# A graph attention layer with a routed expert FFN: setup work of the first steps moved, the first tile table made from 20 graphs, and tile 0 prepared inside the graph loop

### Which function is being tuned?

```python
def gnn(x, adj, W, a):
    h = x @ W                                        # 128 -> 128
    e = leaky_relu(h @ a[:128] + (h @ a[128:]).T, 0.2)
    return softmax(where(adj > 0, e, -9e15), axis=2) @ h

def ffn(x, Wg, bg, W1, b1, W2, b2):                  # 8 experts, 128 -> 512 -> 128
    logits = x @ Wg + bg
    top_w, top_i = top_k(logits, 2); top_w = softmax(top_w)
    return sum over the 2 experts of top_w * (gelu(x @ W1[e] + b1[e]) @ W2[e] + b2[e])

x = x + gnn(layernorm(x), adj, W, a)
x = x + ffn(layernorm(x), Wg, bg, W1, b1, W2, b2)
```

### What does the change do?

- First steps: W^T is copied by ScalarE ahead of the roots of the layer norm; the gate weights and the transposed biases are made on TensorE in step 2 and taken by VectorE in step 3, in bank 6, and the projection no longer waits for them. The transpose of graph 0 no longer waits for the projection's weights. VectorE takes the projection ahead of graphs 4 and 5's statistics.
- The high part of W1 is made by GpSimd and no longer by ScalarE in steps 1 to 8. Expert weights are loaded two experts in a step.
- GA goes from 24 to 20 and NA from 16 to 13, so the second table covers 19 tiles and 7 half tiles.
- Tile 0 is normed in step G+3, turned, copied and split in step G+4 of the graph loop; its first layer starts with chunks 0 and 1 before tile 1 is turned. ScalarE's GELU table is loaded right behind the loop. The second table is made in two parts for each tile.
- SyncE loads tile 0 before the weights and closes each region one tile earlier.

```diff
-GA = 24
-NA = 16
+GA = 20
+NA = 13
@@ SyncE
+                load_tile(j)
                 if j < 2:
                     load_w1(sp, j, experts[j])
-                load_tile(j)
-                if j < 2:
-                    load_w2(sp, j, experts[j])
-                if on(j, RING, E):
-                    close_region(j - RING)
+                if 1 <= j < 3:
+                    load_w2(sp, j - 1, experts[j - 1])
+                if on(j, RING - 1, E):
+                    close_region(j - RING + 1)
@@ GpSimd, weights_lo(e)
                 pool.wait_ge(weights_in[e], 32)
+                pool.tensor_copy(W1hl[:, e, 0, :], W1s[:, w]).then_inc(s["w1_hi"], 1)
                 pool.tensor_copy(W2hl[:, o, 0, :], W2s[:, o, :]).then_inc(s["w2_hi"], 1)
@@ TensorE
-            pe.wait_ge(s["small_in"], 64)
-            nc.tensor.matmul(bank[3][:, D:D + E], centre[:], Wg_sb[:], start=True, stop=True)
-            nc.tensor.transpose(bank[2][:, 0:E * C], b1_rows[:], ident[0:E * C, 0:E * C])
-            nc.tensor.transpose(bank[2][:, E * C:E * C + E], b2_rows[:], ident[0:E, 0:E]).then_inc(s["bias_ps"], 1)
             pe.wait_ge(s["wt_sb"], 1)
             nc.tensor.matmul(bank[1][:, 0:2], WT[:], a_sb[:], start=True, stop=True).then_inc(s["wa_ps"], 1)
-            pe.wait_ge(s["wrep_ready"], 2)
-            pe.wait_ge(s["bias_sb"], 1)
-            pe.wait_ge(s["wa_sb"], 3)
+
+            def gate_and_biases():
...
             def project(g, b):
+                if g == 0:
+                    pe.wait_ge(s["wrep_ready"], 2)
+                    pe.wait_ge(s["wa_sb"], 2)
...
+                if i == G + 4:
+                    turn_x(0)
...
+                if i == 2:
+                    gate_and_biases()
...
-            for j in range(SLOTS + 3):
+            for j in range(1, SLOTS + 3):
+                if j == 1:
+                    up(0, range(0, 2))
                 if on(j, 0, SLOTS):
                     turn_x(j)
                 if on(j, 1, SLOTS):
-                    up(j - 1)
+                    up(j - 1, range(2, C) if j == 1 else range(C))
@@ ScalarE
-            roots1(0)
             act.wait_ge(s["wt_ps"], 1)
             nc.scalar.activation(WT[:], bank[0][:, 0:P], ACT.Copy).then_inc(s["wt_sb"], 1)
+            roots1(0)
             for i in range(G + LAST):
-                if i + 3 < E:
-                    load_weights(i + 3)
+                for e in range(2 * i + 3, min(2 * i + 5, E)):
+                    load_weights(e)
...
-                if 1 <= i <= E:
-                    split_weights(i - 1)
                 if pair_on(i, 5):
                     copy_x1(i - 5)
+                if i == G + 3:
+                    x_norm(0)
+                if i == G + 4:
+                    x_high(0)
...
+            nc.scalar.preload_act_table_set("gelu_and_others")
             act.wait_ge(s["tab_ready"], 2)
             act.wait_ge(s["bias_sb"], 1)
...
-            x_norm(0)
             for j in range(SLOTS + 3):
...
-                if on(j, 0, SLOTS):
+                if j == 1:
+                    gelu(0, experts[0], range(0, 2))
+                if 0 < j < SLOTS:
                     x_high(j)
                 if on(j, 1, SLOTS):
-                    gelu(j - 1, experts[j - 1])
+                    gelu(j - 1, experts[j - 1], range(2, C) if j == 1 else range(C))
@@ VectorE
             take_constants()
+            take_projection()
             for step in range(3):
                 newton_1(0, step)
+            make_mask(0, 0)
             for g in range(B1, AHEAD):
...
-            make_mask(0, 0)
-            take_projection()
             for i in range(G + LAST):
...
+                if i == 3:
+                    take_small()
...
+                if i == G + 4:
+                    x_low(0)
...
             for j in range(SLOTS + 3):
-                if j < 11:
-                    second_table(j)
-                if on(j, 0, SLOTS):
+                for n in range(2 * j, min(2 * j + 2, 11)):
+                    second_table(n)
+                if 0 < j < SLOTS:
                     x_low(j)
```

More of the change, by code:

```diff
@@ L61 @@
     slots_ready base_ready base_init
-    w1_hi w2_hi w1_lo w2_lo
+    w1_hi w2_hi w1_lo w2_lo wgc_ready
     ends_ready table_step tab_ready pads_done
@@ L257, in read_experts @@
         def read_experts(eng, experts, i):
-            if i % 8 == 0 and i < SLOTS:
-                n = min(8, SLOTS - i)
+            if i in (0, 8) or (i >= NA and (i - NA) % 8 == 0 and i < SLOTS):
+                n = min(8, (NA if i < NA else SLOTS) - i)
                 _, values = nc.values_load_multi_w_load_instructions(
@@ L476, in _ @@
             nc.tensor.matmul(bank[3][:, 0:D], centre[:], Wsb[:], start=True, stop=True)
-            pe.wait_ge(s["small_in"], 64)
-            nc.tensor.matmul(bank[3][:, D:D + E], centre[:], Wg_sb[:], start=True, stop=True)
-            nc.tensor.transpose(bank[2][:, 0:E * C], b1_rows[:], ident[0:E * C, 0:E * C])
-            nc.tensor.transpose(bank[2][:, E * C:E * C + E], b2_rows[:], ident[0:E, 0:E]).then_inc(s["bias_ps"], 1)
             pe.wait_ge(s["wt_sb"], 1)
             nc.tensor.matmul(bank[1][:, 0:2], WT[:], a_sb[:], start=True, stop=True).then_inc(s["wa_ps"], 1)
-            pe.wait_ge(s["wrep_ready"], 2)
-            pe.wait_ge(s["bias_sb"], 1)
-            pe.wait_ge(s["wa_sb"], 3)
+            def gate_and_biases():
+                pe.wait_ge(s["small_in"], 64)
+                nc.tensor.matmul(bank[6][:, 0:E], centre[:], Wg_sb[:], start=True, stop=True)
+                nc.tensor.transpose(bank[6][:, E:E + E * C], b1_rows[:], ident[0:E * C, 0:E * C])
+                nc.tensor.transpose(bank[6][:, E + E * C:E + E * C + E], b2_rows[:], ident[0:E, 0:E]
+                                    ).then_inc(s["bias_ps"], 1)
             def transpose_x(g):
@@ L545, in gate @@
             def gate(g):
+                if g == 0:
+                    pe.wait_ge(s["wgc_ready"], 1)
+                    pe.wait_ge(s["bias_sb"], 1)
                 ready2(pe, "x1_t_sb", g)
@@ L564, in count, with turn_x @@
                 m.then_inc(s["count_ps"], 2)
+            def turn_x(i):
+                b = i % RING
+                ready(pe, "xt_normed", i)
+                freed(pe, "xt_lo", i)
+                for q in range(quarters(i)):
+                    m = nc.tensor.transpose(bank[i % 2][:, q * P:(q + 1) * P], xt[:, b, q, 0:D], ident[:])
+                m.then_inc(s["xt_ps"], 1)
             for i in range(G + LAST):
@@ L580, in _, with up @@
                     project(i, i % 2)
+                if i == 2:
+                    gate_and_biases()
                 if on(i, 2, G):
                     attend(i - 2, (i - 2) % 2)
[L585 to L593, removed]
+            def up(i, chunks=range(C)):
                 b, n = i % 2, quarters(i) * P
@@ L596, in up @@
                 pe.wait_ge(w1_in[b], i // 2 * 16 + 16)
-                for c in range(C):
+                for c in chunks:
                     hi, lo = [W1now[:, b, k, c * P:(c + 1) * P] for k in range(2)]
@@ L708, in gate_exp, with x_norm, x_high @@
                 nc.scalar.activation(X[:, g * T:g * T + T2, GAP_EXP], gap[:, 0, :], ACT.Exp).then_inc(s["gap_exp"], 2)
[L710 to L713, removed]
-            roots1(0)
+            def x_norm(i):
+                b = i % RING
+                act.wait_ge(tile_in[b], i // RING * 16 + 16)
+                for q in range(quarters(i)):
+                    m = nc.scalar.activation(xt[:, b, q, 0:D], xt[:, b, q, 0:D], ACT.Identity,
+                                             bias=xt[:, b, q, SHIFT:SHIFT + 1], scale=xt[:, b, q, RSTD:RSTD + 1])
+                m.then_inc(s["xt_normed"], 1)
+            def x_high(i):
+                ready(act, "xt_ps", i)
+                if i >= 2:
+                    act.wait_ge(s["up_ps"], (i - 1) * C)
+                n = quarters(i) * P
+                nc.scalar.activation(xTh[:, i % 2, 0:n], bank[i % 2][:, 0:n], ACT.Copy).then_inc(s["xt_hi"], 1)
             act.wait_ge(s["wt_ps"], 1)
             nc.scalar.activation(WT[:], bank[0][:, 0:P], ACT.Copy).then_inc(s["wt_sb"], 1)
+            roots1(0)
             for i in range(G + LAST):
-                if i + 3 < E:
-                    load_weights(i + 3)
+                for e in range(2 * i + 3, min(2 * i + 5, E)):
+                    load_weights(e)
                 if on(i, 2, G):
@@ L741, in _, with gelu @@
                     copy_h(i, i % 2)
+            nc.scalar.preload_act_table_set("gelu_and_others")
             act.wait_ge(s["tab_ready"], 2)
             act.wait_ge(s["bias_sb"], 1)
-            def x_norm(i):
-                b = i % RING
-                act.wait_ge(tile_in[b], i // RING * 16 + 16)
-                for q in range(quarters(i)):
-                    m = nc.scalar.activation(xt[:, b, q, 0:D], xt[:, b, q, 0:D], ACT.Identity,
```

(24 more changed lines are left out.)

### What did one profiled run look like?

How to read it: one execution, slowest core, us unless ns; L and a number is a source line. 1 busy time by engine, 2 the same in 40 slices (tenths; PEclk the granted TensorE clock), 3 DMA queues, 4 the chain that set the end, 5 groups by cost and what they waited for, 6 DMA issues and landing times.

```text
span 476.9 us, 9405 instructions
## 1 busy us (share of the span) xinstructions
PE 382.1 (80%) x2270; PEld 321.5 (67%) x2270; DVE 378.5 (79%) x1451; ACT 325.9 (68%) x723; POOL 320.1 (67%) x324
## 2 busy tenths in 40 slices
PE   1778889989998972579999999999999999992000
PEld 0556768877887762468888888888888888992000
DVE  4378998889898887189999888888888888882582
ACT  1387778878877851578888888889888887781000
POOL 3165577777777777787777777778777777777000
PEclk9998999999999996589999999999999999998555
DMA  8662245445443993949989777766677656870899
GB/s 231 217 178 68 67 123 134 145 132 147 134 133 110 163 142 100 327 145 304 317 292 299 266 262 245 249 246 247 238 253 257 237 215 237 305 311 26 358 396 301
DMA packets 66437, 102.01 MB, mean 214 GB/s; under 512 B 8685, under 2 KB 46105, under 8 KB 65360
## 3 DMA queue, kind: packets, MB, share of 16 engines
q1 hardware_dynamic: 33392, 37.03, 27.7%
q10 hardware_dynamic: 24352, 47.19, 26.3%
q0 software_dynamic: 8640, 17.19, 11.5%
HBM read 35.00 MB, written 26.40 MB: 129 GB/s over the span
## 4 chain that ended last, share of the span: by engine, by line
POOL 39%; issue 28%; PE 10%; DVE 8%; DMA 6%; ACT 5%; POOLq 1%; ACTq 1%; SPq 1%; DVEq 0%
POOL expert_out L461 25%; POOL routed_rows L445 13%; DMA W2hl<-expert_out 4%; PE bank L533 3%; PE bank L511 3%; DMA X<-in_x_dram 2%; ACT relu_sb L688 2%; PE bank L524 2%; DVE relu_sb L909 1%; ACT pT L704 1%; DVE nmax L916 1%; ACT h_sb L679 1%; PE bank L551 1%; PE bank L501 1%; SPq L380 1%
## 5 line engine op out<-in xcount | busy, mean ns | idle before, releaser
L461 POOL DMA_INDIRECT expert_out<-Wstage,out_row x142 | 165.0, 1162 | 47.4 <-issue 47.4
L445 POOL DMA_INDIRECT routed_rows<-X,slot x128 | 126.4, 988 | 38.9 <-issue 37.4
L767 ACT ACTIVATE Wstage<-bank,bT 128x512 f32<-128x512 f32 (+1 forms) x156 | 96.9, 649 | 2.3 <-PE bank L602 1.6
L1280 DVE TENSOR_TENSOR gTl<-Wstage,gTh 128x1024 fp32r<-128x1024 f32 (+1 forms) x78 | 88.2, 1130 | 2.7
L1278 DVE CAST gTh<-Wstage 128x1024 fp32r<-128x1024 f32 (+1 forms) x78 | 55.2, 708 | 11.9 <-ACT Wstage L767 11.4
L750 ACT ACTIVATE Wstage<-Wstage 128x128 f32<-128x128 f32 x142 | 58.8, 486 | 6.1 <-DMA Wstage<-routed_rows 6.1
L600 PE MATMUL bank<-xTh,W1now 128*128 128x512 f32 (+1 forms) x156 | 62.7, 402 | 0.0
L619 PE MATMUL bank<-gTh,W2now 128*128 128x512 f32 (+1 forms) x156 | 61.4, 393 | 0.0
L602 PE MATMUL bank<-xTh,W1now 128*128 128x512 f32 (+1 forms) x156 | 59.1, 379 | 0.0
L601 PE MATMUL bank<-xTl,W1now 128*128 128x512 f32 (+1 forms) x156 | 59.1, 379 | 0.0
L621 PE MATMUL bank<-gTh,W2now 128*128 128x512 f32 (+1 forms) x156 | 58.2, 373 | 0.0
(11 more groups left out here) (179 smaller groups left out, 807.6 us busy)
## 6 DMA issues: line engine op xcount, KB each, us to landing
W1now<-W1hl ACTq DMA_DIRECT2D x37, 512.0 KB
W2now<-W2hl ACTq DMA_DIRECT2D x37, 512.0 KB, 3.5
Wstage<-routed_rows SPq DMA_DIRECT2D x32, 268.0 KB, 3.0
adj_sb<-in_adj_dram SPq DMA_DIRECT2D x32, 256.0 KB
Wstage<-in_L_ffn_W_dram ACTq DMA_DIRECT2D x16, 256.0 KB, 4.0
W1hl<-expert_out SPq DMA_DIRECT2D x4, 1024.0 KB, 8.1
W2hl<-expert_out SPq DMA_DIRECT2D x4, 1024.0 KB, 16.4
out_dram<-X ACTq DMA_DIRECT2D x8, 512.0 KB, 7.1
```

The costliest lines, as they stand in the source:

```text
L445: pool.indirect_dma_start(xs, bass.IndirectOffsetOnAxis(ap=slot[:, n, k:k + 1], axis=0), X[:, n, :], None).then_inc(rows_sent[0 if g < GA ...
L461: pool.indirect_dma_start(ytok, bass.IndirectOffsetOnAxis(ap=out_row[:, b, q:q + 1], axis=0), ys[:, i % YRING, q, :], None, bounds_check=S ...
L767: nc.scalar.activation(g_sb[:, c, 0:n], U[c][:, 0:n], ACT.Gelu, bias=bT[:, bass.ds(e * C + c, 1)]).then_inc(s["gelu_done"], 1)
L1280: dve.tensor_tensor(gTl[:, b, c, 0:w], g_sb[:, c, 0:w], gTh[:, b, c, 0:w].bitcast(F32), ALU.subtract).then_inc(s["g_lo"], 1)
```

### How long did it take before?

| | |
|---|---|
| time, median of 3 | 478.23 us (477.9 to 479.46) |
| the profiled execution, its own time | 478.59 us |
| its span | 476.9 us |
| TensorE busy | 382.1 us (80%) |
| VectorE busy | 378.5 us (79%) |
| ScalarE busy | 325.9 us (68%) |
| GpSimd busy | 320.1 us (67%) |
| TensorE's share of busy time, 45 to 170 us | 113.90 of 125 us |
| the same, 170 to 200 us | 12.17 of 30 us, mean granted clock 0.69 |
| the same, 240 to 440 us | 191.98 of 200 us |
| chain that ended last | GpSimd 39%, issue 28%, TensorE 10%, VectorE 8%, DMA 6% |

### What did the forecast say?

GpSimd's row scatters and the hand-over to tiles were taken as bounds; 7 us at the loop plus 8 to 9 at the hand-over made some 15 for TensorE, GpSimd 14.5: minus 14.5, so 463.7 us, 8 in 10 between 459 and 469.

### Faster or slower?

Faster: a run takes 2.4% less time than it did.

| | before | after |
|---|---|---|
| time, median | 478.2 us (477.9 to 479.46) | 467.07 us (465.39 to 468.34) |
| ratio | | 0.976 (95%: 0.9723 to 0.9797) |
| span of the profiled execution | 476.9 us | 465.5 us |

What follows compares the result with a forecast made beforehand.

Steps and rivals of the forecast that it cites:

- the two places that count: GpSimd's 128 back-to-back scatters of routed rows, 62.48 to 227.7 us, and the hand-over from graphs to tiles bound the kernel.
- The end moves by what the start of the tiles moves, if GpSimd keeps up.: TensorE runs full from the third tile's first layer to the tiles' end, so an earlier start passes through to the end.
- The start of the graph loop: First steps: projection about 6 us earlier, ScalarE's lost W1 copies perhaps 1 us more, so the loop ends about 7 us earlier.
- The hand-over: 8 to 9 us.: Graphs to tiles: tile 0 no longer waits for its rows (5.6 us) nor for norm, turn and split; 8 to 9 us.
- GpSimd: scatters from 48 us, end near 213, "14.5 us earlier".: GpSimd's weights done before the first slots at 48 us; its scatters of routed rows end near 213 us, 14.5 us earlier.
- Neither side should hold the other.: TensorE's gain of some 15 us and GpSimd's of 14.5 us are about the same, so neither delays the other.
- The way to the other side,: W1 copies keep GpSimd's weights until 62 us, row scatters end at 227 us, tile 3 waits: about 480 us; slower 0.03.

### Why was the prediction right, and which of its steps were not?

The forecast was 463.7 us (459 to 469), faster with a chance of 0.95; measured were 467.07 us. The direction, the two places that count and the range held. The gain was 11.1 us where 14.5 were forecast, and the steps that failed are named below. That the range held owes something to errors that offset each other: GpSimd came 4.7 us later than forecast and a buffer's release cost 1.9 us more than before, but there were 1.7 us to spare at the place where they counted.

**The main cause.** The time follows from two dates, and the later of the two counts. TensorE began the steady run of tiles 16.9 us earlier (the third tile's first layer at 196.46 instead of 213.36 us). GpSimd, which first has to scatter 128 blocks of routed rows without a pause, ended them only 9.8 us earlier (217.9 instead of 227.7 us). The weighted result of tile 3 goes into the y buffer of tile 0 (there are three), and that one is free only when GpSimd has scattered tile 0's result, behind all rows. Tile 3's result waited 7.17 us for it, tile 5's another 2.49 us for tile 2's, and TensorE's last matmul was only 10.6 us earlier. With four y buffers, in memory of their own, instead of three, and all else the same, all waits for y buffers together fell from 10.6 to 0.5 us, TensorE's last matmul came 15.6 us earlier than in the kernel before, and the ratio of the times went from 0.976 to 0.9667, with GpSimd no quicker. That is the loss, shown by its removal.

**"The end moves by what the start of the tiles moves, if GpSimd keeps up."** The condition was the right one, and it was not met. The change has two halves: the setup work of the first steps with the W1 copies on GpSimd, and the hand-over from graphs to tiles (first table from 20 graphs, tile 0 prepared inside the graph loop). With the first half alone the ratio was 0.9817, with the hand-over alone 0.9946. Of the 8.8 us by which the hand-over alone had TensorE earlier at the fourth tile, 1.1 us were left at tile 3's result (235.82 against 236.96 us), since GpSimd's rows ended no earlier than before. Most of what the change brought is the first half's share.

**The start of the graph loop: projection 6 us earlier, loop end 7 us earlier.** The projection moved by 3.35 us (15.81 to 12.46), because ScalarE issued four weight loads in front of the copy that feeds it. With these loads issued at the end of each step the copy came at 9.20 us, and nothing else was gained: the first slots came at 50.23 us against 49.73 us with the loads in front, as VectorE then waited 3.51 us for a load of x and made the masks late. So the loads of x would have held the first steps at this point anyway. The loop's end did move as forecast, 6.7 us by ScalarE's last piece of it (186.15 to 179.44). The copies of W1 that ScalarE no longer makes have a part in that: with them back on ScalarE this piece came at 182.23 us, 2.8 us later, where the prediction had given them 1 us.

**The hand-over: 8 to 9 us.** It held. Alone it had TensorE 8.8 us earlier at the fourth tile; put on top of the first half, it moved the third tile's first layer from 204.21 to 196.46 us, 7.8 us. In all TensorE's start moved by 16.9 us, where some 15 were forecast.

**GpSimd: scatters from 48 us, end near 213, "14.5 us earlier".** This is the step that failed, by 4.7 us. The weights were done at 41.0 us, ahead of the slots, as forecast; giving the W1 copies back to ScalarE put the start of the scatters at 58.79 us and the ratio at 0.988, so the copies' place is worth about half of the whole gain. But the slots of the first graphs came 4.8 us earlier (55.0 to 50.27), not 7: the prediction put the shift of the loop's end on its beginning, where part of it had not yet been gained. The first scatter followed 1.2 us behind the slots, where none was counted, and the 128 scatters took 166.5 instead of 165.2 us.

**"Neither side should hold the other."** It failed for the same reason, and for a second one: the prediction compared two gains and not two dates, and it left out the time between the end of a scatter on GpSimd and the release of its buffer. In the kernel before, the records of tile 0's landing end at 235.2 us and tile 3's result was weighed at 236.96 us without a wait, so TensorE had 1.7 us to spare at most. With the change the buffer was free at 227.3 us, by these records 7.9 us earlier: 9.8 us of the rows, less 0.4 us as the four scatters of tile 0 took longer, less some 1.5 us as they took longer to land. The buffer's 7.9 us and the 1.7 us to spare are the 9.5 us by which tile 3's result moved (236.96 to 227.42 us). The other 1.1 us at the last matmul were gained behind it; what gave them was not tried.

**The way to the other side,** 480 us with weights on GpSimd until 62 us, did not come about as priced: eight more copies of 0.6 us each cost GpSimd 4.8 us, and the waits for ScalarE that went with them had been longer (17.3 us in the first 45 us). But its last step, tile 3's weighted rows waiting for a free buffer behind the scatters, is the very wait that took the loss here, by another way than slow weights.

**A second run of the same kernel** shows the same in small, with a span of 463.8 us. TensorE turned the fourth tile 1.7 us later (197.84 against 196.10 us), yet tile 3's result was weighed 1.7 us earlier (225.68 against 227.42 us), and the last matmul came 1.7 us earlier (420.95 against 422.66 us): the buffer's date counted and not TensorE's. GpSimd began the tiles' scatters at 218.04 us, only 0.15 us earlier; its fourth scatter of tile 0 ended at 222.98 us and VectorE was released 2.7 us later, where in the slower run these were 223.61 us and 3.8 us. The Trainium skill, Perfetto Trace Analysis, section "DMA Instruction — SWDGE (GPSIMD)", says that the end recorded for such a DMA is that of the descriptors' generation and not that of the data's move; by that rule, the traces agree, with these 2.7 and 3.8 us between the two. Why the landing takes 1.1 us more in one run was not tried.

### What carries over to other kernels?

Where two engines feed each other through a ring of buffers, write down for both the date at which each reaches the first reuse of a buffer, before and after; two equal gains say nothing without these dates. That a trace shows no wait there does not mean that there is room: here it was 1.7 us. What is gained for one engine's start alone is given back at the first reuse: with the hand-over alone 8.8 us shrank to 1.1. A backlog that the slower engine works off later (here 1.39 us a scatter from 218 to 262 us, 5.6 us a tile, against TensorE's 6.4) needs one more buffer and not a faster engine; it brought some 4 us here (0.976 to 0.9667 of 478 us).

### What did the runs show of the hardware that was not expected?

- An indirect DMA that writes 128 rows occupied GpSimd 0.96 us as a rule, with 0.30 us in front of it (1.26 us apiece), while the graph loop ran. Once the tiles' loads ran beside it, single scatters of routed rows took up to 1.67 us and single scatters of the tiles' results up to 1.98 us.
- The end of a scatter on GpSimd did not free its buffer: VectorE, waiting for it, was released 1.4 us later (hand-over alone, and W1 copies on ScalarE), 2.7 and 3.8 us later (two runs of the whole change, tile 0) and 5.7 us later (whole change, tile 2: 234.95 to 240.68 us).
- ScalarE's issue of a 256 KB load took 0.34 to 0.55 us as a rule, but 0.76 to 1.33 us for three of the four that were issued between 8.4 and 11.9 us, in the first 15 us, over which the DMA engines' busy share was 0.87; ScalarE did no work for 3.33 us before the copy behind them.
- TensorE's granted clock fell with the lost buffer: 0.92 in the stretch from 218.2 to 240 us, where it had stood idle for 3.2 us, against 1.00 there with four buffers. Behind that gap, from 229.55 to 232.1 us, single matmuls of 512 columns took 0.63 us instead of 0.39; the clock granted from 229.5 to 232.5 us was 0.50, the lower of its two levels (1.2 GHz).
